# Row order of the query and key stacks: (dimension, copy) in place of (copy, dimension)

**Trace summary.** The page is one execution under the profiler, slowest core; times in us unless marked ns, Lnnn a source line. Parts: engine busy times, 40 slices in busy tenths (PEclk is TensorE's granted clock), DMA queues, the critical chain, the costliest instruction groups (busy, mean ns, idle before and its releaser), DMA issues.

```text
span 1241.0 us, 16568 instructions; the slowest of 8 cores (1210.1 to 1241.0 us)
## 1 busy us (share of the span) xinstructions
PE 971.5 (78%) x5536; PEld 473.7 (38%) x5536; DVE 658.6 (53%) x1916; ACT 527.6 (43%) x926; POOL 259.9 (21%) x324
## 2 busy tenths in 40 slices
PE   4859879999846699923387999999998588569567
PEld 2522222332412256612364444544555235124325
DVE  6858758884443331522238698894224555455221
ACT  2415546667513441411245577782112355126332
POOL 4400541600100320300203332462001011001020
PEclk9878979999957899955668597998999689679757
DMA  7422413000134200232502111000001210331110
GB/s 223 143 74 67 100 37 74 14 1 2 42 78 128 57 1 0 67 120 74 165 13 81 51 52 40 2 2 1 1 0 49 93 52 26 98 96 61 30 39 9
DMA packets 44395, 70.16 MB, mean 57 GB/s; under 512 B 11662, under 2 KB 32790, under 8 KB 43542
## 3 DMA queue, kind: packets, MB, share of 16 engines
q1 hardware_dynamic: 43078, 68.80, 18.5%
q10 hardware_dynamic: 1232, 0.30, 0.1%
HBM read 52.46 MB, written 14.62 MB: 54 GB/s over the span
## 4 chain that ended last, share of the span: by engine, by line
PE 49%; DMA 17%; DVE 12%; SPq 10%; issue 7%; ACT 4%; POOL 1%; ACTq 0%; DVEq 0%; POOLq 0%
PE ps L737 7%; PE ps L719 7%; DMA work<-work 6%; PE ps L1288 5%; PE ps L1365 5%; DMA work<-q_parts 5%; PE ps L1323 4%; SPq L1055 4%; SPq L1021 3%; PE ps L1615 2%; PE ps L1616 2%; PE ps L749 2%; PE ps L1404 2%; PE ps L1537 2%; DMA work<-q_own 1%
## 5 line engine op out<-in xcount | busy, mean ns | idle before, releaser
L1705 ACT ACTIVATE work<-ps 128x1024 f32<-128x1024 f32 (+1 forms) x232 | 222.0, 982 | 283.5 <-PE ps L1337 86.3
L1841 DVE TENSOR_REDUCE work<-ps 128x1 f32<-128x512 f32 x320 | 212.9, 689 | 92.2 <-PE ps L1288 90.2
L1288 PE MATMUL ps<-work 96*128 96x512 bf16 x320 | 136.7, 433 | 38.2 <-DMA work<-q_own 14.2
L643 POOL TENSOR_TENSOR work<-work,minus_half 128x2 f32<-128x2 f32 (+1 forms) x36 | 27.1, 754 | 425.7 <-DVE work L855 425.7
L1844 DVE TENSOR_REDUCE work<-ps 128x2 f32<-128x308 f32 x144 | 62.5, 475 | 96.2 <-PE ps L1293 94.2
L737 PE MATMUL ps<-work,weights 128*128 128x512 f32 (+1 forms) x224 | 92.4, 573 | 2.7 <-ACT work L778 2.7
L1323 PE MATMUL ps<-work 98*128 98x512 bf16 x256 | 81.1, 399 | 12.8 <-DMA work<-work 11.3
L1293 PE MATMUL ps<-work 96*128 96x154 bf16 (+1 forms) x288 | 47.0, 286 | 51.0 <-DMA work<-q_parts 33.6
L1288 PEld LDWEIGHTS ps<-work 96*128 96x128 bf16 x320 | 31.5, 100 | 139.0 <-DVE work L1841 81.5
L1365 PE MATMUL ps<-work,v_ones 128*32 128x256 f32 (+1 forms) x960 | 82.5, 418 | 0.6 <-ACT work L1705 0.6
L1254 POOL TENSOR_TENSOR work<-work 128x308 f32<-128x308 f32 x64 | 53.6, 837 | 100.2 <-ACT work L1758 81.7
(11 more groups left out here) (136 smaller groups left out, 1660.3 us busy)
## 6 DMA issues: line engine op xcount, KB each, us to landing
q_parts<-work SPq DMA_DIRECT2D x20, 384.0 KB, 3.5
work<-q_parts SPq DMA_DIRECT2D x37, 192.0 KB
work<-q_parts SPq DMA_DIRECT2D x37, 128.0 KB
k_parts<-work SPq DMA_DIRECT2D x12, 384.0 KB, 4.9
work<-k_parts SPq DMA_DIRECT2D x24, 192.0 KB
work<-k_parts SPq DMA_DIRECT2D x24, 128.0 KB
work<-q_parts SPq DMA_DIRECT2D x37, 64.0 KB
weights<-in_L_xcond_w_ada SPq DMA_DIRECT2D x1, 2304.0 KB, 9.1
```

The source lines that it names most:

```text
L1288: last = nc.tensor.matmul(dst, qs[0:R_PAIRS, j, t * P:(t + 1) * P], k_cols(a, u, R_PAIRS, j, kh * CW, CW), start=True, stop=True)
L1705: nc.scalar.activation(dst, src, ACT.Exp, scale=SCALE).then_inc(exp_done, 1)
L1841: ins_ = nc.vector.tensor_reduce(rows_max[:, j, t, kh:kh + 1], src, AX.X, ALU.max)
```

**Starting point.**

| what | value |
|---|---|
| time, median of 3 runs | 1234.05 us (1232.43 to 1238.59) |
| span of the profiled execution, slowest core | 1241.0 us (cores 1210.1 to 1241.0) |
| PE busy | 971.5 us, 78% |
| DVE busy | 658.6 us, 53% |
| ACT busy | 527.6 us, 43% |
| DMA moved | 70.16 MB in 44395 packets, mean 57 GB/s |
| chain that ended last, by engine | PE 49%, DMA 17%, DVE 12%, SPq 10%, issue 7%, ACT 4% |
| loads work<-q_parts | 37 each of 192, 128 and 64 KB |
| loads work<-k_parts | 24 each of 192, 128 and 64 KB |

**Reference program.**

```python
# every attention, per head (head dimension 16)
scores = einsum('bqhd,bkhd->bhqk', q, k) * 16 ** -0.5
attn = softmax(scores)          # of the top 16 scores alone in the fourth attention
o = einsum('bhqk,bkhd->bqhd', attn, v)
x = x + gate * (o @ w_proj + b_proj)
...
x = x + gate * (act(ln(x) @ w1 + b1) @ w2 + b2)
```

**Change tried.** The row of a stack that holds head dimension d of copy c of a run moves from c * 16 + d to d * n + c, where n is the number of copies in the run. Each DMA then walks d (16) as its outermost dimension and the copies inside it. Query and key stacks are permuted alike, so each score is the sum of the same products. The destination's rows, the bytes and the contiguous pieces stay as they were; in `hand_on`, each copy's 16 rows now lie n apart.

```diff
@@ queries
-                    src = src.rearrange("x (d j) t -> x d (j t)", j=HG)
-                    sp.dma_start(q_view(a, p)[at * HD:(at + n) * HD, :, :], src.to_broadcast([n, HD, HG * a[3]]))\
+                    src = src.rearrange("x (d j) t -> d x (j t)", j=HG)
+                    sp.dma_start(q_view(a, p)[at * HD:(at + n) * HD, :, :], src.to_broadcast([HD, n, HG * a[3]]))\
                         .then_inc(q_loaded[p % 4], 16)
@@ hand_on
-                        dst = q_view(a, 0)[pair * HD:(pair + 1) * HD, :, :].rearrange("p j t -> p (j t)")
+                        dst = q_view(a, 0)[at * HD + pair - at:(at + pairs) * HD:pairs, :, :].rearrange("p j t -> p (j t)")
@@ keys
-                    sp.dma_start(dst, src.rearrange("x (d j) t -> x d (j t)", j=HG)).then_inc((k_second_loaded if chunk else k_loaded)[u], 16)
+                    sp.dma_start(dst, src.rearrange("x (d j) t -> d x (j t)", j=HG)).then_inc((k_second_loaded if chunk else k_loaded)[u], 16)
```

**After the run.** New time over old: 0.8982, so faster.

The changed kernel took 1111.51 us (median of 5 runs) against 1236.47 us for the kernel before in the same series (5 runs): ratio 0.8982, 95% interval 0.8937 to 0.9027, so about 10% faster. The prediction's direction held; its 1159 us and its range from 1120 us did not.

What follows compares the result with a forecast made beforehand. Query and key loads on few DMA engines were taken to set the windowed stage's pace. Cuts of 69 and 18 us made 87 us, of which 75 us were kept after waits on VectorE and TensorE: 1159 us, between 1120 and 1200 us.

Steps and rivals of the forecast that it cites:

- The mechanism: Query and key loads: each sits on as few engines as its outermost dimension counts (3, 2 or 1); 16 outermost spreads it over all.
- the size of the cut: On the chain: 69 us off query and key loads plus 18 us off small transfers between tiles, 87 us.
- the 154 us: Two load lines of the queue and the query loads' DMAs on the chain: 45% off, 69 us.
- the 71 us of the small transfers between tiles: Transfers that queue behind the loads, 5.7% of the chain: a quarter off, 18 us.
- What came back: Waits on VectorE and TensorE, which then bound the stages, take back part of 87 us, leaving 75 us.
- some 30 us: Windowed attention stage's start, the clearest single piece: some 30 of the 75 us gained there.
- My 29 us: Windowed stage's start: 48 loads at 0.6 us each would be issued in 29 us.
- The rival: Backlog from queue's descriptor work or shared DRAM reads; each issue 0.4 us longer, about 1260 us; chance of slower 0.04.

**Why the prediction had the direction and missed the size.**

The main cause of the gain is that each load of a query or key stack now runs on 16 DMA engines; before, the DMA of three pairs ran on 3 engines and that of two pairs on 2. With the old row order kept and each copy loaded by its own DMA on 16 engines the kernel took 1137.26 us against 1238.41 us before, and the same DMAs held to two engines took 1339.37 us. The changed kernel took 1111.51 us against 1236.47 us before in its own series, where 1159 us had been predicted, between 1120 and 1200 us.

- **The mechanism was right.** The prediction said that each load sits on as few engines as its outermost dimension counts, and that 16 outermost would spread it over all. It was read from the start of the windowed attention's stage, where the DMA engines were a third busy while the SyncE queue took 1.9 us for each key load. After the change the share in that stretch is 0.91 at 231 GB/s, and a key load takes the queue 0.72 us. One detail was wrong: the DMA of a single pair was not on one engine but on 16. With one small closing packet for each engine, 84 stacks going from 3 and 2 engines to 16 and 16 add 2268 packets, which is all that the count rose by (from 43078 to 45346), so the DMA of a single pair added none. The Trainium skill has the rule that this fits ("DMA: Bandwidth & Descriptors", section "Why a DMA increments its semaphore by 16 and not by 1"): dimensions of size 1 are left out when the number of engines is chosen.
- **The step that failed was the size of the cut.** From the chain that ended last in the kernel before, I took 45% off the 154 us of the two load lines of the queue and the query loads' landings, and a quarter off the 71 us of the small transfers between tiles, 87 us in all. Neither share was worked out from a row. DMA and SPq, which hold these four, fell from 335 to 100 us on the chain. The small transfers fell from 71 to 44 us (4.0% of 1107.4), 38%, not a quarter. The other 56 us at most (100 - 44) hold what is left of the 154 us, so at least 98 us of those went, 64%, not 45%. On top of that, up to 110 us of other DMA and queue time on the chain, stores and other loads of the same queue, was in no term of mine, and at least 54 us of it went too, since 56 us is all that is left of it and of the 154 us together. (The shares by engine are whole per cents, so each of these figures is good to some 10 us.)
- **What came back was also undersized.** I let 12 us come back as waits on other engines; PE and DVE alone took 85 us more of the chain. Some 18 us of this is no wait: the MLP of the second layer took 117.4 us in place of 99.0 us on the profiled core, at a granted clock of 0.81 in place of 0.99. The two errors partly cancel: 235 us less of DMA and queue, some 100 us more of the rest, 134 us between the two spans.
- **A better base stood in the trace before.** TensorE, 78% busy, was the engine to keep fed, and its own waits for landings came to 160.1 us, of which 121.6 us were for queries and keys. After the change they are 29.4 us, and the 130.7 us less are the 133.6 us between the two spans but for 3 us. With single copies on 16 engines they are 67.8 us, with two engines 244.1 us. Beforehand the 160.1 us would have been a ceiling: that 82% of it would go was to be read nowhere. Chain shares name what was last at each moment, not what would be left if it went.
- **Where it came.** At the start of the windowed attention's stage, for which I expected some 30 us, the queue issues the first 14 stacks in 32.6 us where it took 72.9 us, 40 us less. My 29 us for issuing 48 loads there at 0.6 us each was close: the 14 stacks are 42 DMAs, and a few stores and weights stand among them.
- **The rival fell.** I named as the way to the slower side that the backlog lay in the queue's own work or in the DRAM reads of eight cores, and that spreading a load would make each issue 0.4 us longer. A query load's issue takes 580 ns (median) after the change and took 699 ns before; in a quiet stretch three take 1.80 us after and 1.83 us before. Nor did DRAM reads set the limit: that stretch went from 116 and 97 GB/s to 231 GB/s with all eight cores at work.

The row order itself is not what gains: the kernel that kept the old one and reached 16 engines by more DMAs kept 7.9 of the 10.2%, and what the last 2.3% are was not separated, though its six loads for each stack in place of three make more issues the likeliest reason. Changing only queries gave 1174.2 us and only keys 1176.77 us, 5.0 and 4.7%. With queries alone on 16 engines TensorE still waited 47.3 us for query landings, against 4.6 us with both, so the narrow key loads had held up the query loads behind them in the same queue.

**What to carry to other kernels.**

Look at the outermost dimension of both sides of every DMA, broadcasts and stacks of copies above all: if it is 2 or 3, put a dimension of 16 outside, as here, and let the consumer's row order follow, where both operands of a matmul can be permuted alike. The mark in a profile is a low DMA share together with issues that take the queue longer than the same form does in a quiet stretch; the packet count gives the number of engines, one small closing packet for each. For the size of the gain, start from the waits for landings of the engine that is to be kept busy, as the most that can go, and not from shares of the chain.

**What the runs showed of the hardware that was not expected.**

- Each engine of a DMA leaves one packet under 512 B. The counts of the six kernels differ exactly by this, to the packet: 43078 before, 45346 changed, 49378 with single copies, 44266 and 44158 with queries or keys alone, 42322 with two engines.
- A backed-up engine holds the issuing queue. With single copies, six key loads took 2.73 us on 16 engines; on two engines, the burst of 24 took 31.02 us, 1.3 us each.
- TensorE's granted clock took part of the gain back on the slowest core of the profiled execution. In the MLP of the second layer, core 4 was granted 0.81 for 117.4 us in the changed kernel, against 0.99 before, with PE busy for nearly the whole stretch in both. Each stretch of 20 us from 746 to 846 us shows 0.81, so it is no mean of stretches at the two levels of 1.2 and 2.4 GHz. The first row below is of the kernel before:

```profile
850.00:949.00 99.00, 95.81 (x320) 58.54 (x319) 32.02 (x77) 17.53 (x26) 10.64 (x15) 0.99 0.00 1
```

and this one of the changed kernel:

```profile
734.60:852.00 117.40, 114.50 (x318) 67.65 (x319) 32.29 (x79) 17.64 (x26) 10.65 (x15) 0.81 0.00 1
```

The same matmuls, by line, on core 4 and then on core 0 of the changed kernel:

```profile
L737 PE MATMUL ps<-work,weights 128*128 128x512 f32 x128 | 67.6, 700 | 1.0 <-ACT work L778 1.0
```

```profile
L737 PE MATMUL ps<-work,weights 128*128 128x512 f32 x128 | 55.3, 593 | 1.0 <-ACT work L778 1.0
```

Core 5 had the same stretch at 0.81 and ended at 1106.3 us. The other six cores ran these matmuls at 593 ns and ended between 1074.1 us (core 0) and 1101.1 us (core 1), so an estimate from these spans is that it costs the slowest core's time some 6 us and not 18. No core had it in the profiled execution of any other kernel here. What made the clock lower on the two cores was not tried, and stays open.
